# The last expert layer cut into 32 whole tiles and 11 pieces of 32 rows

## The chip, the cores and the metric

The program runs on one core of one Trainium2 chip. The metric is the device time of one execution in microseconds (us). The kernel before took 1338.82 us, the median of three runs (1337.71 to 1339.58).

## The reference

The reference is a language-model tower of two layers over 2 x 1024 tokens with 256 channels. Tokens are embedded (signs times scales). Each layer does `h = h + attention(norm(h))` and `h = h + experts(norm(h))`. Layer 0 has softmax attention with 16 heads and a mixture of 8 experts of width 256 plus a shared one. Layer 1 has a linear attention with Chebyshev features. Its mixture, around which everything here turns, is this:

```python
probs = softmax(x @ gate_w.T)                 # 2048 tokens, 8 experts
topw, sel = top_k(probs, 2);  topw = topw / topw.sum(-1)
gu = einsum('th,efh->etf', x, gate_up_w)      # 256 -> 2 x 1024
hact = gu[..., 1024:] * gelu(gu[..., :1024])
out = sum over the two chosen e of topw[e] * (hact[e] @ down_w[e].T)    # 1024 -> 256
```

Only the two chosen experts of a token have to be computed: 2 x 2048 = 4096 (token, expert) rows. All of it is float32.

## The kernel before

The stages follow one another: embedding and projections, attention of layer 0 (some 480 us), router and experts of layer 0, Chebyshev attention of layer 1 (to about 835 us), router of layer 1 (to about 890 us), experts of layer 1 (to the end). Each stage is written per engine; engines meet at semaphores, and each engine keeps the order that its program has. A stage's program starts once all engines have ended the one before.

**Router of layer 1** (`stage_router`, layer 1). VectorE makes softmax and the two choices, counts rows per expert with TensorE, gives each expert a number of tiles of 128 rows, rounded up (L987 to L992), and each row a slot (`find_slots`, L997 to L1005). With at most 7 tiles lost to rounding there are `NRT` = 32 + 7 = 39 tiles. `number_tiles` (L1029 to L1033, packed by L1021 to L1024) writes which expert each tile has; SyncE reads that (`tab_ready`) and loads the first tile's weights (L1176). The search (L1043 to L1066; TensorE at L1137) finds which row stands in each slot: `row_ids`.

**Experts of layer 1** (`stage_experts`, layer 1) is a loop over the 39 tiles with a head of 5 and a tail of 2 written out, and the rest in a hardware loop of four tiles a round. For tile j:

- GpSimd gathers its 128 rows from DRAM (L1158) and later adds the 128 results to the output in DRAM (L1301, a DMA that adds); each add waits for the one before (`added`).
- SyncE loads the expert's 2 MB of first weights, `mem.gu[j % 2]` (L1176), once the first product of tile j - 2 has ended, so each of the two buffers is refilled while the other is used. The second weights of all 8 experts lie in SBUF (`mem.dn`).
- TensorE runs, in program order: turn the rows of tile j + 1 (L1445, two transposes, which ScalarE copies out at L1355), the first product of tile j (L1464, 32 matrix products of 128 columns), the second product of tile j - 1 (L1490, 8 of 256 columns). A float32 product is two instructions in the trace, so these are 64 and 16.
- ScalarE takes the gelu of the gate half (L1348), VectorE multiplies it with the up half into `hT` (L1403), which frees the banks 1 to 4 of the first product, and scales the second product with the row's weight (L1423).

The first product of tile j + 1 writes the banks of tile j, so it waits for L1403 of tile j (`hact_ready`); the second product of tile j - 1 stands between the two:

```python
if not fixed(j) or j < n_tiles - 1:
    turn_rows(j + 1, (s + 1) % 4)
...
first_product(j, s % 2, of, r, u)
...
second_product(j - LAG, (s - LAG) % 2, of(-LAG))      # LAG = 1
```

## Time and profile before

| | before |
|---|---|
| median of three runs | 1338.82 us |
| profiled execution, and its span | 1336.13 us, 1334.2 us |
| TensorE busy | 1229.5 us (92%), mean granted clock 0.962 |
| VectorE, ScalarE, GpSimd busy | 705.1, 515.2, 232.9 us |
| moved by DMA | 157.64 MB |
| L1464, first product of the 39 tiles | 2496 instructions, 286.9 us busy |
| L1490, second product (both layers) | 780 instructions, 182.4 us busy |

The span runs from the first to the last instruction; the execution's own time is 1.9 us longer. Matrix products are pipelined, so a group's mean duration is longer than the distance from one to the next; distances come from the starts. A granted clock of 1.00 is 2.4 GHz and 0.50 is 1.2 GHz.

### The profile page before, as it was taken

The page shows a single profiled execution, that of the slowest core. Times are in us where ns is not written, and L with a number is a line of the kernel's source. Part 1 is how long each engine was busy: PE and PEld are TensorE (multiplying, and loading weights), DVE is VectorE, ACT ScalarE, POOL GpSimd, SP SyncE. Part 2 cuts the span into 40 slices and gives each one's busy share as a digit, 9 for nine tenths or more (in the row PEclk, how much of TensorE's full clock was granted, in tenths as well). Part 3 has the DMA queues.
Part 4 walks back from the last instruction along what each step waited for, and adds up shares of the span by engine and source line. Part 5 has one row for each costly group of instructions (what it writes and reads, how often), then busy time and mean ns, then how long its engine had stood idle before and what let it go on. Part 6 is the DMA issues. An engine that isn't in the chain of part 4 may idle for free. (4 is left out here: it accounts for less than half of the span.)

```text
span 1334.2 us, 22188 instructions
## 1 busy us (share of the span) xinstructions
PE 1229.5 (92%) x7596; PEld 746.2 (56%) x7597; DVE 705.1 (53%) x1386; ACT 515.2 (39%) x1001; POOL 232.9 (17%) x251
## 2 busy tenths in 40 slices
PE   3979999999999998899988998839999999999996
PEld 2612333323333254555545432539999999999995
DVE  6797888878888326666657597561111111111111
ACT  1517777767777744233325633411111111111110
POOL 5030000000000002265630000011222222222211
PEclk9969999999999999999998998959999999999998
DMA  4545302320300042222233000647666666666661
GB/s 126 169 138 156 58 16 36 50 41 12 49 2 3 1 171 68 61 82 72 85 114 116 1 2 2 257 164 255 215 213 215 219 220 225 223 224 225 216 211 12
DMA packets 49871, 157.64 MB, mean 118 GB/s; under 512 B 7938, under 2 KB 30018, under 8 KB 43524
## 3 DMA queue, kind: packets, MB, share of 16 engines
q1 hardware_dynamic: 37798, 134.39, 31.0%
q0 software_dynamic: 12000, 22.30, 7.8%
q8 instruction: 44, 0.72, 0.2%
q14 instruction: 29, 0.23, 0.1%
HBM read 133.90 MB, written 23.67 MB: 118 GB/s over the span
## 5 line engine op out<-in xcount | busy, mean ns | idle before, releaser
L574 DVE TENSOR_REDUCE NM<-banks 128x1 f32<-128x1024 f32 x256 | 300.5, 1218 | 60.8 <-PE banks L620 60.1
L554 ACT ACTIVATE arena<-banks 128x512 f32<-128x512 f32 x512 | 266.5, 603 | 99.8 <-PE banks L651 97.6
L1464 PE MATMUL banks<-arena 128*128 128x128 f32 x2496 | 286.9, 276 | 1.6 <-DMA arena<-in_gu 1.6
L1464 PEld LDWEIGHTS banks<-arena 128*128 128x128 f32 x2496 | 283.7, 193 | 1.9 <-issue 1.9
L1490 PE MATMUL banks<-arena 128*128 x780 | 182.4, 381 | 4.3 <-DVE arena L1418 1.8
L1403 DVE TENSOR_TENSOR arena<-arena,banks 128x1024 f32<-128x1024 f32 x39 | 47.7, 1222 | 253.9 <-PE banks L1464 253.9
L620 PE MATMUL banks<-arena 96*128 96x512 bf16 x512 | 168.6, 402 | 6.8 <-DVE NM L574 3.1
L651 PE MATMUL banks<-arena 99*128 99x512 bf16 x512 | 153.0, 384 | 4.1 <-issue 2.8
L1490 PEld LDWEIGHTS banks<-arena 128*128 128x128 f32 x780 | 142.1, 190 | 23.5 <-issue 7.4
L660 PE MATMUL banks<-arena 128*32 128x512 f32 x1024 | 145.6, 608 | 0.0
L1355 ACT ACTIVATE arena<-banks 128x256 f32<-128x256 f32 x78 | 29.5, 378 | 259.4 <-PE banks L1445 259.3
L1158 POOL DMA_INDIRECT arena<-rows,next_ids x70 | 68.6, 981 | 331.8 <-DVE next_ids L1382 315.6
L651 PEld LDWEIGHTS banks<-arena 99*128 99x128 bf16 x512 | 40.2, 97 | 131.1 <-DVE NM L574 73.4
L620 PEld LDWEIGHTS banks<-arena 96*128 96x128 bf16 x512 | 48.2, 98 | 111.2 <-ACT arena L554 46.1
L1348 ACT ACTIVATE arena<-banks 128x512 f32<-128x512 f32 x78 | 42.3, 594 | 130.4 <-PE banks L1464 130.4
L1455 PE MATMUL banks<-arena 128*128 x156 | 75.3, 605 | 0.0
L1423 DVE TENSOR_SCALAR arena<-banks,arena 128x256 f32<-128x256 f32 x39 | 18.9, 484 | 105.1 <-PE banks L1490 105.1
L1301 POOL DMA_INDIRECT out_rows<-arena x39 | 61.8, 1585 | 48.8 <-DVE arena L1423 38.4
L496 POOL CAST MP<-NM 128x16 bf16<-128x16 f32 x16 | 3.2, 198 | 252.7 <-DVE NM L574 252.7
L1158 POOL DMA_INDIRECT arena<-rows,row_ids x8 | 7.7, 963 | 225.2 <-POOLq L836 198.6
L1821 PE MATMUL banks<-arena 32*32 32x512 f32 x704 | 41.7, 625 | 5.1 <-ACT xT L1619 5.1
L1715 DVE SCALAR_TENSOR_TENSOR arena<-arena 128x1024 f32<-128x1024 f32 x32 | 37.4, 1219 | 13.7 <-ACT arena L1612 12.6
(187 smaller groups left out, 1158.6 us busy)
## 6 DMA issues: line engine op xcount, KB each, us to landing
arena<-in_gu SPq DMA_DIRECT2D x39, 2048.0 KB, 7.7
arena<-qk_parts SPq DMA_DIRECT2D x96, 128.0 KB, 5.6
arena<-in_dn SPq DMA_DIRECT2D x8, 1024.0 KB, 7.9
qk_parts<-arena SPq DMA_DIRECT2D x16, 384.0 KB, 3.0
arena<-in_w SPq DMA_DIRECT2D x1, 4608.0 KB, 18.3
rows<-xw SPq DMA_DIRECT2D x2, 2176.0 KB, 8.6
arena<-parts SPq DMA_DIRECT2D x8, 512.0 KB, 7.5
arena<-in_w SPq DMA_DIRECT2D x1, 2304.0 KB, 8.9
```

The costliest lines, as they stand in the source:

```text
L554: nc.scalar.activation(mem.e[:, u % 4, j * N:(j + 1) * N], mem.ps[:, pair_of(unit_mod(s, qb, u)).start + j, :], ACT.Exp).then_inc(exp_done, 1)
L574: nc.vector.tensor_reduce(mem.NM[:, qb, mb:mb + 1], mem.ps[:, pair, :], AX.XY, ALU.max, negate=True).then_inc(ms_free, 1)
L620: ins = nc.tensor.matmul(mem.ps[:, pair.start + kh, :], QO[0:KROWS, s, hh, q0:q0 + P], KO[0:KROWS, s, hh, kh * N:(kh + 1) * N], start=True ...
L651: nc.tensor.matmul(mem.ps[:, bank + j, :], KO[0:KMAX, s, hh, kc * P:(kc + 1) * P], QO[0:KMAX, s, hh, qb * N:(qb + 1) * N], start=True, sto ...
L660: ins = nc.tensor.matmul(mem.ps[32 * hh:32 * hh + 32, 6 + qb, :], mem.vst[:, s, kc, hh, :], mem.e[:, u % 4, j * N:(j + 1) * N], start=(kc ...
L1158: nc.gpsimd.indirect_dma_start(out=xg[:, s, :], out_offset=None, in_=mem.rows[layer], in_offset=bass.IndirectOffsetOnAxis(ap=ids.bitcast(U ...
L1301: nc.gpsimd.indirect_dma_start(out=acc, out_offset=bass.IndirectOffsetOnAxis(ap=meta[:, (s - LAG) % 4, NE:NE + 1].bitcast(U32), axis=0), i ...
L1348: ins = nc.scalar.activation(g[:, p, q * N:(q + 1) * N], mem.ps[:, GU[0] + q, :], ACT.Gelu)
L1403: nc.vector.tensor_tensor(hT[:, p, :, :].rearrange("p c t -> p (c t)"), g[:, p, :], mem.ps[:, GU[1]:GU[1] + 2, :].rearrange("p a b -> p (a ...
L1455: ins = nc.tensor.matmul(mem.ps[:, GU[p], :], xgT[:, p, k, :], w[:, k, :], start=(k == 0), stop=(k == KD - 1))
L1464: ins = nc.tensor.matmul(at, mem.gu[:, p, k, f * P:(f + 1) * P], xgT[:, p, k, :], start=(k == 0), stop=(k == KD - 1))
L1490: ins = nc.tensor.matmul(mem.ps[:, Y, 0:D], hT[:, p, c, :], w2[:, c, :], start=(c == 0), stop=(c == FT - 1))
```

## The change

The 4096 rows of layer 1 are cut into exactly 32 whole tiles of 128 rows and 11 pieces of up to 32 rows. Experts with the largest rests get a whole tile for the rest, until 32 are reached; the rests of the others become pieces. Four pieces form a "quad" (three quads, the twelfth place repeats the eleventh), and the four pieces of a quad are computed with one column group of 32 of TensorE's array each, with the weights as the moving operand.

- The number of instructions is fixed by the program, whatever the rows. All loops of the stage are written out; layer 0 keeps its own stage with its loop. The counting semaphore of VectorE's steps is shared by the stages.
- A pass (`PASS_AT`, eight of them, after tiles 1, 5, 9, 13, 17, 21, 25 and 28) computes 128 of the 1024 hidden columns for all three quads: `quad_up` (24 products of 256 columns, in sets of four), a gelu and a product per quad on ScalarE and VectorE, three transposes in the middle of tile i's second product, three copies on ScalarE, `quad_down` (12 products of 256 columns, summed over the passes in banks 5 and 6).
- In tile i of a pass, the second product of tile i stands in the pass, and is left out in the next round.
- The weights of a pass are 11 pieces of 128 x 768 float32 from a new array `units`, loaded by SyncE into buffers that earlier stages have left, four, four and three behind the loads for tiles i + 2 to i + 4.
- The router counts whole tiles and pieces on VectorE (`full_tiles_and_quarters`); the experts' numbers are worked out on GpSimd (`number_units`) and no longer on VectorE. The first two loads of `gu` and the first two gathers stand in the router's stage. The destinations of the rows are worked out on VectorE behind tile 0, and the rows' weights are kept for all tiles, with no copies of ids per tile.
- A quad's rows may go to the token's first or second choice; each quad is added twice, with the rows that are not meant sent to spare rows. The six adds stand behind that of tile 28.

```diff
+NFULL = TOP_K * T // P
+QUARTERS = 11
+NQUAD = -(-QUARTERS // 4)
+NR1 = NFULL + NQUAD
+UNIT = KD * 2 * P + D
+PASS_AT = (1, 5, 9, 13, 17, 21, 25, 28)
+FULL_WORDS = -(-NFULL // 4)
+N_TAB = FULL_WORDS + NQUAD
+MARK_1 = 32
...
+    def number_units(link):
+        nc.gpsimd.wait_ge(bases_ready, 1)
+        at_unit = units_at.rearrange("p (t b) -> p t b", b=2 * NE)
+        link(nc.gpsimd.tensor_scalar(mem.units[:, 0:NE], mem.bases[:, 0, :], 4.0, None, ALU.mult))
+        link(nc.gpsimd.tensor_tensor(at_unit, mem.const[:, K_UNIT:K_UNIT + 4 * N_TAB, None].broadcast_to(
+            [P, 4 * N_TAB, 2 * NE]), mem.units[:, None, :].broadcast_to([P, 4 * N_TAB, 2 * NE]), ALU.subtract))
+        link(nc.gpsimd.tensor_scalar(at_unit, at_unit, 0.0, None, ALU.is_ge))
+        for half in (NE, NE // 2, 2, 1):
+            link(nc.gpsimd.tensor_tensor(at_unit[:, :, 0:half], at_unit[:, :, 0:half], at_unit[:, :, half:2 * half], ALU.add))
+        of_tile, again = at_unit[:, :, 0], at_unit[:, :, 1]
+        link(nc.gpsimd.tensor_scalar(again, of_tile, NE + 0.5, -float(NE), ALU.is_gt, ALU.mult))
+        link(nc.gpsimd.tensor_tensor(again, of_tile, again, ALU.add))
+        link(nc.gpsimd.tensor_scalar(mem.of_tile[:, :], again, -1.0, None, ALU.add))
...
+                for i in range(2):
+                    load_gate_up(sp, mem, io, tile_expert(nc, sp, word, i), i)
...
+                number_units(step_counter(pool, unit_step, [0]))
+                pool.wait_ge(rows_out, 32)
+                pool.wait_ge(ids_ready, 2)
+                for j in range(2):
+                    gather_rows(nc, mem, mem.row_ids[:, j:j + 1], layer, j)
...
+            def full_tiles_and_quarters():
...
+                link(nc.vector.scalar_tensor_tensor(c128, count[:, :, None].broadcast_to([P, NE, NT]), 1.0 - P,
+                                                    j128[:, None, :].broadcast_to([P, NE, NT]), ALU.add, ALU.is_gt))
+                link(nc.vector.tensor_reduce(whole, c128, AX.X, ALU.add))
...
+                link(nc.vector.tensor_reduce(parts, c32, AX.X, ALU.add))
+                link(nc.vector.tensor_reduce(rank, above, AX.X, ALU.add))
+                link(nc.vector.tensor_scalar(grown, rank, mem.wholes[:, 0:1], NFULL - 0.5, ALU.add, ALU.is_lt))
...
+                link(nc.vector.tensor_tensor(ee, small[:, 0:2, None, :].broadcast_to([P, 2, NE, NE]),
+                                             lower[:, None, :, :].broadcast_to([P, 2, NE, NE]), ALU.mult))
+                link(nc.vector.tensor_reduce(mem.bases[:, :, :], ee, AX.X, ALU.add))
+                link(nc.vector.tensor_tensor(end, mem.bases[:, 0, :], full, ALU.add), False)
+                link(nc.vector.tensor_scalar(first_unit, mem.bases[:, 1, :], 4.0 * NFULL, None, ALU.add))
+                nc.vector.memset(mem.r2[:, 0:1], 0.0).then_inc(bases_ready, 1)
+                link(nc.vector.scalar_tensor_tensor(beyond, full[:, None, :].broadcast_to([P, NT, NE]), float(P), place,
+                                                    ALU.mult, ALU.is_le), False)
+                link(nc.vector.scalar_tensor_tensor(shift, first_unit, 0.25, end, ALU.mult, ALU.subtract))
+                link(nc.vector.tensor_tensor(beyond, beyond, shift[:, None, :].broadcast_to([P, NT, NE]), ALU.mult))
+                link(nc.vector.tensor_tensor(beyond, beyond, mem.bases[:, 0:1, :].broadcast_to([P, NT, NE]), ALU.add))
+                link(nc.vector.scalar_tensor_tensor(slotm, beyond, float(P), place, ALU.mult, ALU.add))
...
-            if layer == 1:
-                number_tiles()
-                nc.vector.memset(mem.r2[:, :], 0.0).then_inc(tab_ready, 1)
...
+def load_unit(engine, mem, io, e, c, u):
+    engine.dma_start(mem.unit[u], io["units"][bass.ds(e, 1), c, :, :].rearrange("o p n -> (o p) n")).then_inc(mem.units_in, 16)
...
+def stage_last_experts(nc, mem, io, sem):
...
+    XT, GATE, UP, Y = 0, 1, 3, 7
+    GQ, HQ = (1, 2, 3), (4, 1, 2)
...
+            def load_units(c, units):
+                if c >= 1:
+                    sp.wait_ge(q_down, NQUAD * c)
+                for u in units:
+                    load_unit(sp, mem, io, of_unit(4 * FULL_WORDS + u), c, u)
+            sp.wait_ge(mem.acc_in, 16 * (T // N + 1))
+            load_units(0, range(QUARTERS))
+            for i in range(2, NFULL):
+                sp.wait_ge(gu_ps, 2 * i - 2)
+                load_gate_up(sp, mem, io, of(i), i % 2)
+                for c in range(1, FT):
+                    late_by = i - 2 - PASS_AT[c - 1]
+                    if 0 <= late_by < 3:
+                        load_units(c, range(4 * late_by, min(4 * late_by + 4, QUARTERS)))
...
+            def add_rows(ids, rows):
+                if sent[0]:
+                    pool.wait_ge(added, 16 * sent[0])
+                pool.sem_inc(mem.may_add, 1)
+                nc.gpsimd.indirect_dma_start(
+                    out=out, out_offset=bass.IndirectOffsetOnAxis(ap=ids.bitcast(U32), axis=0),
+                    in_=rows, in_offset=None, compute_op=ALU.add).then_inc(added, 16)
+                sent[0] += 1
...
+            for i in range(NFULL + 1):
+                if 4 + i < NFULL:
+                    load(4 + i)
+                if i >= 1:
+                    pool.wait_ge(y_ready, i)
+                    add_rows(to_full[:, i - 1:i], y[:, (i - 1) % 4, :])
+                if i == PASS_AT[-1] + 1:
+                    pool.wait_ge(yq_ready, NQUAD)
+                    for v in range(NQUAD):
+                        for k in range(TOP_K):
+                            add_rows(to_quad[:, k, v:v + 1], yq[:, v, :])
+            pool.wait_ge(added, 16 * (TOP_K * NQUAD + NFULL))
...
+            def quad_gates(c):
+                for v in range(NQUAD):
+                    act.wait_ge(qup, NQUAD * c + v + 1)
+                    nc.scalar.activation(gq[:, v, :], mem.ps[:, GQ[v], 0:P], ACT.Gelu).then_inc(qg, 1)
+                for v in range(NQUAD):
+                    act.wait_ge(qT_ps, NQUAD * c + v + 1)
+                    nc.scalar.activation(hqT[:, v, :], mem.ps[:, HQ[v], 0:P], ACT.Copy).then_inc(qT_kept, 1)
...
+            def quad_products(c):
+                for v in range(NQUAD):
+                    dve.wait_ge(qg, NQUAD * c + v + 1)
+                    nc.vector.tensor_tensor(hq[:, v, :], gq[:, v, :], mem.ps[:, GQ[v], P:2 * P], ALU.mult).then_inc(qact, 1)
...
+            for i in range(NFULL):
+                dve.wait_ge(gu_ps, 2 * i + 2)
+                if i >= 2:
+                    dve.wait_ge(y_ps, i - 1)
+                dve.wait_ge(g_ready, 2 * i + 2)
+                nc.vector.tensor_tensor(hT[:, i % 2, :, :].rearrange("p c t -> p (c t)"), g[:, i % 2, :],
+                                        mem.ps[:, UP:UP + 2, :].rearrange("p a b -> p (a b)"),
+                                        ALU.mult).then_inc(hact_ready, 1)
+                if i >= 1 and i - 1 not in PASS_AT:
+                    scale(i - 1)
+                keep_weight(i)
+                if i == 0:
+                    destinations()
+                if i in PASS_AT:
+                    quad_products(PASS_AT.index(i))
+                    scale(i)
+                if i == PASS_AT[0]:
+                    keep_quarter_weights()
+                if i == PASS_AT[-1]:
+                    scale_quads()
+            scale(NFULL - 1)
...
+            def second_product(i, between=lambda: None):
+                pe.wait_ge(hact_ready, i + 1)
+                if i == 0:
+                    pe.wait_ge(mem.dn_in, 16 * NE)
+                if i >= 1:
+                    pe.wait_ge(y_ready, i)
+                dn = mem.dn[:, bass.ds(of(i), 1), :].rearrange("p o (c n) -> p (o c) n", c=FT)
+                for c in range(FT):
+                    if c == FT // 2:
+                        between()
+                    ins = nc.tensor.matmul(mem.ps[:, Y, 0:D], hT[:, i % 2, c, :], dn[:, c, :],
+                                           start=(c == 0), stop=(c == FT - 1))
+                ins.then_inc(y_ps, 1)
...
+            def quad_up(c):
+                i = PASS_AT[c]
+                pe.wait_ge(xqT_kept, NQUAD)
+                pe.wait_ge(mem.units_in, 16 * QUARTERS * (c + 1))
+                pe.wait_ge(hact_ready, i + 1)
+                for v in range(NQUAD):
+                    for k in range(KD):
+                        for q in range(4):
+                            ins = nc.tensor.matmul(mem.ps[32 * q:32 * q + 32, GQ[v], 0:2 * P],
+                                                   xqT[:, v, k, 32 * q:32 * q + 32],
+                                                   unit_of(v, q)[:, k * 2 * P:(k + 1) * 2 * P],
+                                                   start=(k == 0), stop=(k == KD - 1))
+                    ins.then_inc(qup, 1)
+            def quad_turn(c):
+                for v in range(NQUAD):
+                    pe.wait_ge(qact, NQUAD * c + max(v, 0) + 1)
+                    nc.tensor.transpose(mem.ps[:, HQ[v], 0:P], hq[:, v, :], mem.ident).then_inc(qT_ps, 1)
+            def quad_down(c):
+                for v in range(NQUAD):
+                    pe.wait_ge(qT_kept, NQUAD * c + v + 1)
+                    for q in range(4):
+                        ins = nc.tensor.matmul(sums_of(v)[32 * q:32 * q + 32, :], hqT[:, v, 32 * q:32 * q + 32],
+                                               unit_of(v, q)[:, KD * 2 * P:UNIT],
+                                               start=(c == 0 and v % 2 == 0), stop=(c == FT - 1), skip_group_check=True)
+                    ins.then_inc(q_down, 1)
+            turn_rows(0)
+            for i in range(NFULL):
+                if i + 1 < NFULL:
+                    turn_rows(i + 1)
+                first_product(i)
+                if i >= 1 and i - 1 not in PASS_AT:
+                    second_product(i - 1)
+                if i == 0:
+                    for v in range(2):
+                        turn_quad_rows(v)
+                if i == 1:
+                    turn_quad_rows(2)
+                if i in PASS_AT:
+                    c = PASS_AT.index(i)
+                    quad_up(c)
+                    second_product(i, lambda: quad_turn(c))
+                    quad_down(c)
+            second_product(NFULL - 1)
```

## Rows read from the trace of the kernel before

**Rows 1.** Windows: length; busy PE, PEld, DVE, ACT, POOL; PEclk, DMA share, GB/s.

```profile
1000.00:1100.00 100.00, 100.00 (x752) 95.56 (x752) 18.32 (x46) 13.22 (x27) 23.20 (x18) 1.00 0.68 216
```

**Rows 2.** The chain that ended last: start us, us, what.

```profile
949.57 0.22 PE banks L1445 x2
949.78 7.15 PE banks L1464 x64
956.93 3.46 PE banks L1490 x16
...
1057.99 7.15 PE banks L1464 x64
...
1323.62 1.55 POOL out_rows L1301
```

**Rows 3.** Timeline of one tile's other engines: start us, us, engine, line, operation.

```profile
1061.60 1.08 ACT L1348 ACTIVATE arena<-banks 128x512 f32<-128x512 f32 x2 [3.10 <-PE banks L1464]
...
1065.18 1.22 DVE L1403 TENSOR_TENSOR arena<-arena,banks 128x1024 f32<-128x1024 f32 x1 [6.27 <-PE banks L1464]
...
1068.93 0.38 ACT L1355 ACTIVATE arena<-banks 128x256 f32<-128x256 f32 x1 [6.24 <-PE banks L1445]
1069.05 0.48 DVE L1423 TENSOR_SCALAR arena<-banks,arena 128x256 f32<-128x256 f32 x1 [2.65 <-PE banks L1490]
```

**Rows 4.** Timeline of PE in the Chebyshev stage: column groups beside whole products.

```profile
763.47 3.70 PE L1780 MATMUL banks<-xT,arena 128*128 128x512 f32 x8 [0.55 <-DVE arena L1698]
767.10 4.94 PE L1797 MATMUL banks<-arena,xw 128*32 128x352 f32 x64
771.97 3.70 PE L1780 MATMUL banks<-xT,arena 128*128 128x512 f32 x8
```

**Rows 5.** Timeline of PE in the attention of layer 0.

```profile
303.37 1.06 PE L660 MATMUL banks<-arena 128*32 128x512 f32 x8
304.37 0.61 PE L651 MATMUL banks<-arena 99*128 99x512 bf16 x2
```

**Rows 6.** Timeline and windows (columns as in rows 1): PE behind two waits.

```profile
811.08 12.63 PE L1821 MATMUL banks<-arena 32*32 32x512 f32 x176 [3.98 <-ACT xT L1619]
...
906.27 5.93 PE L1464 MATMUL banks<-arena 128*128 128x128 f32 x51 [1.65 <-DMA arena<-in_gu]
...
812.80:817.00 4.20, 4.20 (x48) 1.22 (x40) 4.13 (x3) 1.06 (x2) 0.00 (x0) 0.50 0.00 0
...
906.00:910.00 4.00, 3.73 (x33) 3.77 (x34) 0.00 (x0) 0.00 (x0) 0.95 (x1) 1.00 0.84 336
```

**Rows 7.** DMA issues: what, queue, count, size of one, median us to landing.

```profile
arena<-in_gu SPq DMA_DIRECT2D x39, 2048.0 KB, 7.7
...
arena<-in_b SPq DMA_DIRECT2D x1, 2048.0 KB, 15.5
```

**Rows 8.** Timeline of the router of layer 1.

```profile
873.65 0.17 DVE L986 COPY small<-banks 128x8 f32<-128x8 f32 x1 [0.48 <-PE banks L1130]
...
875.01 0.29 DVE L997 SCALAR_TENSOR_TENSOR scratch<-small,banks 128x128 f32<-128x128 f32 x1
...
879.12 0.09 DVE L1029 MEMSET tf<- 128x42 f32 x1
...
881.78 1.44 DVE L1049 TENSOR_TENSOR arena<-arena,const 128x1248 bf16<-128x1248 f32 x1
...
883.00 0.37 SPq L1176 DMA_DIRECT2D arena<-in_gu  x1
...
890.72 0.99 POOL L1158 DMA_INDIRECT arena<-rows,row_ids  x1 [198.56 <-POOLq L836]
```

**Rows 9.** Groups of GpSimd's instructions: count, busy us, mean ns.

```profile
L876 POOL TENSOR_TENSOR h<-h,arena 128x4096 f32<-128x4096 f32 x1 | 8.8, 8849 | 63.9 <-DVE xw L157 63.9
...
L500 POOL CAST MP<-mr 128x16 bf16<-128x16 f32 x16 | 3.2, 198 | 1.0
```

**Rows 10.** The adds to the output (L1301), from issue to landing.

```profile
DMA to landing us min/median/max: 3.6/3.8/4.1
```

532 lines of the change are left out of this document (335 added, 197 removed).

## The prediction, made before the changed kernel was run

> **What bounds the kernel now.** I read the chain that ended last first. In the experts of layer 1 the reader is to see only TensorE in it: two transposes 0.22 us, first product 7.15, second product 3.46, and again [rows 2]. Ten tiles later the same piece starts at 1057.99 instead of 949.78, so a tile takes 108.21 / 10 = 10.82 us, the plain sum of the three: nothing waits. The windows say the same: TensorE busy 100.00 of 100 us at a granted clock of 1.00, the DMA engines at 0.68, the other engines under a quarter [rows 1]. So a tile that goes is worth its whole 10.82 us, and whatever TensorE does instead counts in full.
>
> **What goes.** 39 tiles become 32: 7 x 10.82 = 75.7 us.
>
> **What a pass adds on TensorE.** A product of 256 columns as two instructions costs 3.46 / 8 = 0.433 us, so 0.216 an instruction [rows 2]. Four products in four column groups cost as much as one if they overlap. The Chebyshev stage does this: 64 instructions of 352 columns, 128*32, take 771.97 - 767.10 = 4.87 us [rows 4]. Sixteen in a row would take 16 x 0.216 x 352 / 256 = 4.75, so the overlap is whole but for 0.12. Hence per pass `quad_up`: 3 quads x 2 halves x 2 instructions x 0.216 = 2.60 us; `quad_down`: 3 x 2 x 0.216 = 1.30; three transposes at 0.11: 0.33.
>
> A change between whole and column-group shapes costs something. In the attention eight instructions of 512 columns in four groups take 304.37 - 303.37 = 1.00 us from start to the next kind [rows 5], against 2 x 0.216 x 2 = 0.86: 0.14. The 0.12 above is one change or two; the eight whole products beside them take 767.10 - 763.47 = 3.63 instead of 8 x 0.432 = 3.46 [rows 4], 0.17. I take 0.15 a change (bounds 0 and 0.3); a pass has four, into and out of `quad_up` and `quad_down`: 0.60.
>
> The Trainium skill ("TensorEngine Tiling (Array Packing)", Key Properties) says that changing the tiling mode drains TensorE, which speaks against eight passes cut into the tiles. The trace agrees and puts it at about 0.15 us. If a change were free, the sum would be 8 x 0.60 = 4.8 us lower.
>
> Sum of the pass itself: 2.60 + 1.30 + 0.33 + 0.60 = 4.83 us.
>
> **The wait that a pass makes.** The first product of tile i + 1 may not start before L1403 of tile i has emptied its banks. L1403 starts 0.04 us behind the first product and takes 1.22 [rows 2, 3]; today the second product of 3.46 us covers it. After a pass that cover is spent: tile i's second product stood in the pass, so in the round after it nothing but two transposes lies between two first products. TensorE then waits about 0.04 + 1.22 + 0.06 - 0.22 = 1.10 us (0.06 is my estimate of the way from VectorE to TensorE). That is 5.93 us a pass, 8 x 5.93 = 47.4 us. Queued behind the waiting first product is all of TensorE, and on ScalarE the next gelu.
>
> The pass's own chain I cost at nothing. The third quad's columns are done 2.60 us after the pass begins; a gelu of 128 columns (under the 0.38 us that 256 columns take at L1355 [rows 3]) and a product of 128 on VectorE (estimate 0.3) follow, so about 0.8 us; TensorE meanwhile has half of tile i's second product, 1.73 us. The three copies behind the transposes, 3 x 0.3 us, lie under the other half. If both covers failed by their whole length it would be 0.5 to 1 us a pass, 4 to 8 us in all.
>
> Writing out the loop I cost at nothing: the head of five tiles, already written out, and the loop have the same period [rows 2], with fetches and register reads hidden under 7 us of products.
>
> **The weights of the pieces.** 11 x 128 x 768 x 4 bytes = 4.33 MB a pass, 34.6 MB in all, against 7 x 2.1 = 14.7 MB saved. Four tiles and a pass last 4 x 10.82 + 5.93 = 49.2 us. The four tiles need 0.68 x 43.3 = 29.4 us of the DMA engines [rows 1], so 19.8 are left for 4.33 MB: 218 GB/s would do. The loads of `gu` reach 2.10 MB / 7.7 us = 272 with all their latency [rows 7]. So they fit on average. SyncE issues them behind `gu`, so `gu` for the third tile after a pass queues behind four pieces; by the same rate it is there about 2 to 4 us early. Tightest is the last pass, only three tiles after the one before: its last three pieces are asked for two products ahead, about 14 us, behind 3.7 MB. I put 1 us there (0 to 4).
>
> **Start of the stage.** VectorE's five steps from L986 to L997 take 875.01 - 873.65 = 1.36 us [rows 8]; the new counting is some 23 steps, about half of them without a wait, estimated 4.6 us: +3.2. `number_tiles`, 881.78 - 879.12 = 2.66 us [rows 8], leaves VectorE's path; the search's end is one step shorter. The ids come within 0.3 us of before. The experts' numbers are now on GpSimd: 2.15 ns an element for two operands (8849 / 4096) and 0.2 us for a small step [rows 9] make about 8 us for its 17 steps (704 elements in the largest), so the first load leaves near 886.7 instead of 883.00 [rows 8]. It needs 7.7 us [rows 7], until 894.4, and two loads now lie ahead of the first gather, which was issued at 890.72 with the queue empty. I expect tile 0 some 1.2 us later (-1 to +5). Tile 1 no longer waits for its own load, but the L1403 wait ends nearly as late (the 1.65 us of [rows 6]). In front of pass 0 stand two transposes and a copy more: 0.7.
>
> **The end.** From the end of the last pass, tiles 29 to 31 take 0.22 + 7.15 + 1.10 + 0.22 + 7.15 + 3.46 + 7.15 + 3.46 + 0.9 + 3.73 = 34.5 us, and the last add is issued 1.3 us behind that, as before (its issue today: 1323.62 [rows 2]). GpSimd meanwhile has nine adds in a chain, each waiting for the one before: 9 x (3.8 + 0.3) [rows 10] = 36.9 us. So the adds end about 1.0 us later than TensorE would ask (0 to 4: at the slowest landing, 4.1, it is 3.7).
>
> **The sum.** -75.7 + 47.4 + 0.7 + 1.2 + 1.0 + 1.0 = -24.4 us. On the profiled execution, 1336.13 (span 1334.2 and 1.9 around it), that is 1311.7. The median of the runs shown is 2.7 above the profiled one, so I say 1338.8 - 24.4 = 1314.4, rounded to 1314.
>
> **Rivals.**
>
> 1. *The pieces' weights become the bound; slower.* One load in the trace does only 2.10 MB / 15.5 us = 135 GB/s (`in_b`, [rows 7]). At that rate a pass's 4.33 MB need 32 us beside the 29.4: four tiles and a pass last 61.5 us, in all 8 x 61.5 + 4 = 496 against 39 x 10.82 = 422, so about 1413. It decides from the point where 52 us are reached, a rate under about 190 GB/s. Against it: that load is a broadcast to 128 partitions, the pieces are rows of 3 KB. Chance 6%.
>
> 2. *The clock falls with each pause.* After a wait of 3.98 us the next products ran at 0.50 for about 6 us, which costs 3 us [rows 6]. If a pause of 1.1 us did that, 8 x 3 = 24 us would be lost: about 1338, no change. Against it: after a wait of 1.65 us the window stands at 1.00 [rows 6]. Chance 5%.
>
> 3. *The column groups overlap less, or the pass's chain shows.* The covers named above fail by 1 us a pass, or three groups' worth of overlap comes from four: 3.90 x 4 / 3 - 3.90 = 1.3 us a pass. Either gives 8 to 10 us: about 1324; both 1333. Against it: both stages with column groups show four. Chance 14%. The Trainium skill ("TensorE: Matmul & The Clock Gate", Part 3, Measured speedup against the span model) states 3.07 for four row groups and 2.38 for three column groups; by 3.07 it would be an estimated 9.4 us more. The trace here shows whole overlap.
>
> 4. *The covers are better than I think.* No cost for the changes, no wait behind a pass, none of the small terms: 8 x 4.23 - 75.7 = -42, about 1297. Against it: the program's order. Chance 6%.
>
> That the change doesn't do what it says is hardly open: the number of instructions doesn't hang on the rows.
>
> **How the numbers follow.** My forecast has 69%, with its own range 1306 to 1322 (changes at 0 or 0.3: 4.8 either way; start, end and last pass: -4 to +10). The range for 8 in 10 takes in rival 3 and half of the faster one, and a margin for both halves of rival 3 together: 1300 to 1331. 0.2%, or 2.7 us, is what a measurement here can tell from no change. Faster: 69 + 14 + 6 and a little of the second, 90%; same 4%; slower 6%.
>
> **What would show it.** L1464 with 2048 instructions; tiles without a pass still 10.82 us apart; a pass of 4.8 us beside its tile; a wait of about 1.1 us of TensorE for L1403's successor in every second round after a pass, eight times; the windows at 1.00; DMA share near 0.8. The prediction is wrong if TensorE waits for a piece's weights or for `gu` more than once or twice, if the clock is under 1.00 between 920 us and the end, or if the sets of four lie further apart than 0.216 us.

## The result and the profile after

The median falls from 1337.96 us (10 runs) to 1333.59 (10 runs): the ratio is 0.9967, with a 95% interval of 0.9955 to 0.9979. That is 4.4 us, where 24 had been forecast.

The first question is in which stretch the other 20 us are. I cut each trace at four instructions: the first product of the projection with which layer 1's router begins (L732 before, L744 after), the first product of tile 1, the last scaling on VectorE, and the last add to the output.

| stretch, us | before | after | change | forecast |
|---|---|---|---|---|
| router to first product of tile 1 (836.01, 906.27; 842.37, 924.74) | 70.3 | 82.4 | +12.1 | +1.2 and 0.7 |
| tile 1 to last scaling (1322.31; 1315.77) | 416.0 | 391.0 | -25.0 | -27.3 |
| last scaling to last add (1323.62; 1325.81) | 1.3 | 10.0 | +8.7 | +1.0 |
| sum | | | -4.2 | -24.4 |

The sum agrees with the medians. The two profiled executions don't: their spans are 1334.2 and 1335.9, since the one of after reaches the router 6.4 us later; the experiments come back to that.

The windows of after answer [rows 1], with the same columns:

```profile
1000.00:1100.00 100.00, 97.63 (x817) 88.44 (x816) 16.04 (x30) 14.66 (x36) 20.61 (x16) 1.00 0.79 279
```

TensorE is idle 2.37 us of 100, the clock stands at 1.00, and the DMA share is the 0.8 of the forecast. TensorE's timeline over four tiles and a pass answers [rows 2] (start, us, engine, line, operation, output and inputs, shape, count, in brackets the idle time ahead and what ended it; L1799 is the first product, L1815 the second, L1831 `quad_up`, L1840 `quad_turn`, L1846 `quad_down`):

```profile
994.21 7.31 PE L1799 MATMUL banks<-arena 128*128 128x128 f32 x64
1001.36 0.38 PE L1778 MATMUL banks<-const,arena 128*128 128x128 f32 x2
1002.93 7.38 PE L1799 MATMUL banks<-arena 128*128 128x128 f32 x64 [1.19 <-DVE arena L1752]
...
1013.82 7.31 PE L1799 MATMUL banks<-arena 128*128 128x128 f32 x64
...
1024.64 7.31 PE L1799 MATMUL banks<-arena 128*128 128x128 f32 x64
1031.79 3.62 PE L1815 MATMUL banks<-arena 128*128 x16
1035.34 1.27 PE L1831 MATMUL banks<-h,arena 128*32 128x256 f32 x17
...
1038.06 1.99 PE L1815 MATMUL banks<-arena 128*128 x8
1039.89 0.49 PE L1840 MATMUL banks<-const,arena 128*128 128x128 f32 x3
1040.22 1.89 PE L1815 MATMUL banks<-arena 128*128 x8
1042.05 0.83 PE L1846 MATMUL banks<-h,arena 128*32 128x256 f32 x9
...
1043.75 2.51 PE L1799 MATMUL banks<-arena 128*128 128x128 f32 x21
```

Two tiles without a pass are 1024.64 - 1013.82 = 10.82 us apart, as before. Four tiles and a pass last 1043.75 - 994.21 = 49.54 us, 49.2 forecast: the pass costs 49.54 - 4 x 10.82 = 6.26. In it TensorE is idle 1.19 us where the wait was forecast, but the wait costs more than its idle time. The round with the wait takes 1002.93 - 994.21 = 8.72 from product to product, where 7.15 and 0.22 [rows 2] make 7.37: 1.35 more, since without a wait a product starts 0.22 behind the two transposes, before their 0.38 are over. The next round takes 1013.82 - 1002.93 = 10.89, another 0.07. So the wait costs 1.42 and the pass's own work 6.26 - 1.42 = 4.84. `quad_up` takes 1038.06 - 1035.34 = 2.72, the turns 0.33, `quad_down` 1.43 up to the next tile's transposes.

The loss at the start is in the timeline of the router's end (all engines, after; this answers [rows 8]):

```profile
880.00 0.17 DVE L1037 COPY small<-banks 128x8 f32<-128x8 f32 x1 [0.47 <-PE banks L1230]
...
884.13 1.38 POOL L858 TENSOR_TENSOR arena<-const,units 128x704 f32<-128x704 f32 x1
884.24 1.41 DVE L1084 TENSOR_TENSOR arena<-arena,bases 128x128 f32<-128x128 f32 x1
885.60 1.98 POOL L860 TENSOR_SCALAR arena<-arena 128x704 f32<-128x704 f32 x1
...
886.01 0.50 DVE L1091 TENSOR_TENSOR mask<-mask,scratch 128x128 f32<-128x128 f32 x1
...
896.23 0.23 POOL L876 CAST tab<-arena 128x11 int32<-128x11 f32 x1
897.55 1.02 SPq L1281 DMA_DIRECT2D arena<-in_gu  x2
898.83 0.18 DVE L1159 TENSOR_SCALAR row_ids<-arena 128x35 int32<-128x35 int32 x1
899.83 1.08 POOL L1258 DMA_INDIRECT arena<-rows,row_ids  x1 [3.38 <-DVE row_ids L1159]
901.21 0.96 POOL L1258 DMA_INDIRECT arena<-rows,row_ids  x1 [0.30 <-issue]
...
909.66 0.66 PE L1778 MATMUL banks<-const,arena 128*128 128x128 f32 x2 [11.37 <-PEq L878]
...
911.34 9.36 PE L1799 MATMUL banks<-arena 128*128 128x128 f32 x64
...
924.03 0.66 PE L1786 MATMUL banks<-const,arena 128*128 128x128 f32 x4 [3.34 <-DMA arena<-rows,row_ids]
```

Counted from the copy of the counts (L1037, before L986 at 873.65), the loads of `gu` leave at 17.55 us where they left at 9.35 [rows 8]. The row numbers come at 898.83, 18.8 behind the copy (15.9 before). The two gathers are issued beside two loads of 2 MB and land in 7.2 and 8.0 us, where the first gathers of before landed in 2.8. Then no engine computes until 909.5, and TensorE's first transposes wait for L878, the end of the router's block. That line's own view (engine queue, operation, count, ns least/median/most) says who holds the block:

```profile
L878 POOLq DRAIN  x2: 5604/7448/9293, 551.5 to 900.1; - x2
```

GpSimd's drain of layer 1 takes 9.29 us from 900.1. Behind it the gathers of the pieces' rows are issued beside 4 MB of the pieces' weights, and TensorE waits 3.34 us more for them ahead of tile 1. So the 12.1 us are three things: the row numbers come 2.9 later, from there to the first product of tile 0 it takes 12.5 us in place of 5.8, and from that product to tile 1's 13.4 in place of 11.0.

The loss at the end is in the timeline of the adds (L1623) and the last scaling (L1734); it answers the last row of [rows 2]:

```profile
1280.73 1.55 POOL L1623 DMA_INDIRECT out_rows<-arena  x1 [5.49 <-DVE arena L1734]
1285.28 1.55 POOL L1623 DMA_INDIRECT out_rows<-arena  x1 [3.00 <-DMA out_rows<-arena]
1289.81 1.55 POOL L1623 DMA_INDIRECT out_rows<-arena  x1 [2.98 <-DMA out_rows<-arena]
1298.26 1.55 POOL L1623 DMA_INDIRECT out_rows<-arena  x1 [6.90 <-DMA out_rows<-arena]
...
1315.77 0.48 DVE L1734 TENSOR_SCALAR arena<-banks,arena 128x256 f32<-128x256 f32 x1 [4.01 <-PE banks L1815]
...
1325.81 1.55 POOL L1623 DMA_INDIRECT out_rows<-arena  x1 [3.01 <-issue]
```

From tile 28's add at 1280.73 the six adds of the pieces and those of tiles 29 to 31 follow one another, 4.6 us apart, once 8.45 (the last load of `gu` was on its way then). TensorE and VectorE are through at 1316.25 and the chain is not.

### The profile page after: what moved, and what is told of

Same layout as the page of the kernel before. It is cut to its first block and busy times, and to the rows that moved or that the text cites. A ratio compares the mean times of both kernels' runs of the same rounds, so it can differ in the third digit from the quotient of the medians.

```text
span 1335.9 us, 21998 instructions
## 1 busy us (share of the span) xinstructions
PE 1203.4 (90%) x7628; PEld 696.0 (52%) x7629; DVE 703.0 (53%) x1341; ACT 517.7 (39%) x1031; POOL 237.8 (18%) x264
## 5 line engine op out<-in xcount | busy, mean ns | idle before, releaser
L566 ACT ACTIVATE arena<-banks 128x512 f32<-128x512 f32 x512 | 266.6, 602 | 102.7 <-PE banks L663 100.7
L1799 PE MATMUL banks<-arena 128*128 128x128 f32 x2048 | 236.5, 277 | 9.5 <-DVE arena L1752 9.5
L1799 PEld LDWEIGHTS banks<-arena 128*128 128x128 f32 x2048 | 233.4, 193 | 11.3 <-ACT arena L1656 11.2
L632 PE MATMUL banks<-arena 96*128 96x512 bf16 x512 | 172.4, 411 | 4.8 <-DMA arena<-qk_parts 2.9
L1752 DVE TENSOR_TENSOR arena<-arena,banks 128x1024 f32<-128x1024 f32 x32 | 39.1, 1221 | 243.3 <-PE banks L1799 243.3
L1815 PE MATMUL banks<-arena 128*128 x512 | 118.0, 381 | 0.8 <-DVE arena L1734 0.8
L1815 PEld LDWEIGHTS banks<-arena 128*128 128x128 f32 x512 | 94.2, 190 | 15.7 <-issue 4.5
L1258 POOL DMA_INDIRECT arena<-rows,row_ids x36 | 35.4, 982 | 308.5 <-DVE arena L1709 262.0
L1680 ACT ACTIVATE arena<-banks 128x512 f32<-128x512 f32 x64 | 34.7, 594 | 120.4 <-PE banks L1799 120.4
L1488 PE MATMUL banks<-arena 128*128 x156 | 75.3, 605 | 0.0
L1623 POOL DMA_INDIRECT out_rows<-arena x38 | 60.0, 1580 | 52.8 <-DMA out_rows<-arena 22.2
L1656 ACT ACTIVATE arena<-banks 128x256 f32<-128x256 f32 x32 | 12.3, 385 | 145.6 <-PE banks L1778 145.6
L1734 DVE TENSOR_SCALAR arena<-banks,arena 128x256 f32<-128x256 f32 x32 | 15.5, 484 | 82.3 <-PE banks L1815 76.7
L1506 PE MATMUL banks<-arena 128*128 x156 | 41.2, 387 | 3.4 <-DVE arena L1455 2.2
```

The costliest lines, as they stand in the source:

```text
L566: nc.scalar.activation(mem.e[:, u % 4, j * N:(j + 1) * N], mem.ps[:, pair_of(unit_mod(s, qb, u)).start + j, :], ACT.Exp).then_inc(exp_done, 1)
L632: ins = nc.tensor.matmul(mem.ps[:, pair.start + kh, :], QO[0:KROWS, s, hh, q0:q0 + P], KO[0:KROWS, s, hh, kh * N:(kh + 1) * N], start=True ...
L1488: ins = nc.tensor.matmul(mem.ps[:, GU[p], :], xgT[:, p, k, :], w[:, k, :], start=(k == 0), stop=(k == KD - 1))
L1506: ins = nc.tensor.matmul(mem.ps[:, Y, 0:D], hT[:, p, c, :], w2[:, c, :], start=(c == 0), stop=(c == FT - 1))
L1623: nc.gpsimd.indirect_dma_start(out=out, out_offset=bass.IndirectOffsetOnAxis(ap=ids.bitcast(U32), axis=0), in_=rows, in_offset=None, compu ...
L1752: nc.vector.tensor_tensor(hT[:, i % 2, :, :].rearrange("p c t -> p (c t)"), g[:, i % 2, :], mem.ps[:, UP:UP + 2, :].rearrange("p a b -> p ...
```

## Experiments

The runs, with the same three stretches of each trace. Differences below are to the changed kernel, 1333.59 us. The runs were made in three series, in which the kernel before had medians of 1337.27, 1336.79 and 1339.6 us, so a difference of medians across series is uncertain by 2 to 3 us; the ratios are to the kernel before in the same series, and the stretches are of one trace each.

| run | median us | to tile 1 | middle | end |
|---|---|---|---|---|
| changed kernel | 1333.59 | 82.4 | 391.0 | 10.0 |
| gathers_later | 1330.14 | 79.1 | 391.0 | 10.9 |
| gu1_later | 1333.64 | 80.9 | 392.2 | 10.8 |
| units_on_vector | 1332.44 | 79.1 | 391.0 | 10.9 |
| start_clear | 1326.71 | 76.2 | 391.2 | 10.1 |
| passes_early | 1337.50 | 81.6 | 391.8 | 13.8 |
| spread_adds | 1334.28 | 82.4 | 391.5 | 12.0 |
| adds_together | 1326.56 | 82.9 | 392.7 | 1.6 |
| both_ends | 1318.35 | 75.7 | 391.9 | 1.3 |
| spread_down | 1351.15 | 82.6 | 404.2 | 12.5 |
| both_down | 1308.40 | 76.2 | 381.3 | 1.4 |

### The start: gathers_later, gu1_later, units_on_vector

One edit in each of three kernels. All gathers behind the end of the router's block:

```diff
-                pool.wait_ge(rows_out, 32)
-                pool.wait_ge(ids_ready, 2)
-                for j in range(2):
-                    gather_rows(nc, mem, mem.row_ids[:, j:j + 1], layer, j)
...
-            for j in (2, 3):
+            for j in range(4):
```

> The first two gathers stand in the experts' stage again; nothing else is changed. Theory A (GpSimd's drain at the end of the router's stage waits for its own gathers, so the stage ends at 909.5 instead of 900): the stage ends within 1 us of the row ids (about 900 on the time axis of the changed kernel), GpSimd's drain is under 1 us, and SyncE's loads of the pieces begin near 900.5 instead of 910.4. The first product still waits for its rows, which now land behind the two 2 MB loads and the pieces: TensorE's first product 0 to 3 us earlier than 911.3. Theory B (the stage's end waits for SyncE's two loads to land): the end stays at 909.5 and the first product comes 2 to 3 us later, as the gathers are issued only then.

Only one load of `gu` in the router, the second at the head of the experts' stage:

```diff
-                for i in range(2):
-                    load_gate_up(sp, mem, io, tile_expert(nc, sp, word, i), i)
+                load_gate_up(sp, mem, io, tile_expert(nc, sp, word, 0), 0)
...
+            load_gate_up(sp, mem, io, of(1), 1)
             load_units(0, range(QUARTERS))
```

> The load for tile 1 is issued first thing in the experts' stage instead of in the router's. Theory A (the gathers land late because they share the queue with 4 MB, and the drain waits for them): with 2 MB ahead the drain is 3 to 5 us shorter, the first product starts 3 to 5 us earlier against the router's start; tile 1 then waits for its own load, so the first product of tile 1 gains only 0 to 3 us. Theory B (the drain has nothing to do with the loads): the drain stays at 9.3 us. Whole time: 0 to 4 us less than the changed kernel.

The numbering of the units on VectorE, ahead of the search (its 17 steps with `nc.vector` in place of `nc.gpsimd`):

```diff
-                number_units(step_counter(pool, unit_step, [0]))
...
-                nc.vector.memset(mem.r2[:, 0:1], 0.0).then_inc(bases_ready, 1)
+                number_units(link)
```

> The numbers of the experts are worked out on VectorE right behind the bases, with the same 17 steps, instead of on GpSimd beside VectorE. Theory A (VectorE and GpSimd slow each other down: a 128x128 product of VectorE took 1.41 us instead of 0.29 beside GpSimd's work, a step of GpSimd over 44 elements 1.41 us): the 17 steps take 4 to 6 us on VectorE instead of 12.7, the slowed steps go back to 0.29 and 0.17, the first loads leave 6 to 8 us earlier against the router's start, the row ids come 2 to 3 us later; first product 3 to 6 us earlier. Theory B (those steps are slow for their operands, not for the neighbour): the product stays at 1.41 us and the ids come 5 us later.

Measured: ratios to the kernel before 0.9935 (0.9913 to 0.9957), 0.9966 (0.9948 to 0.9984) and 0.9964 (0.9945 to 0.9984). The drains of GpSimd, layer 0's and layer 1's, in gathers_later; layer 1's is the least, 0.33 us:

```profile
L878 POOLq DRAIN  x2: 331/3028/5725, 547.0 to 891.6; - x2
```

The same line in gu1_later, where layer 1's is the most, 6.36 us with one load ahead of the gathers:

```profile
L878 POOLq DRAIN  x2: 5705/6034/6362, 547.8 to 896.2; - x2
```

So the drain lasts until the gathers have landed, and they land late since the loads of `gu` lie ahead. Taking the gathers out of the block gains 3.3 us and no more, for they still queue: the first is issued at 895.36 beside loads issued at 892.91, and TensorE's first transposes follow at 902.76. Delaying tile 1's load gains 1.5 at the start and loses 1.2 behind it: tile 1's first product comes behind a wait of 4.64 us, the granted clock is 0.63 from 919 to 923, and the product takes 8.54 us instead of 7.31. The drain is 2.9 us shorter, where 3 to 5 had been expected. With the numbering on VectorE and GpSimd idle, VectorE's other steps have their usual length (units_on_vector), the loads leave 7.3 us earlier, the row numbers come 2.7 later, and tile 0 starts 2.9 earlier, a little under the 3 to 6 expected:

```profile
886.94 0.29 DVE L1082 TENSOR_TENSOR arena<-arena,bases 128x128 f32<-128x128 f32 x1
...
888.23 0.17 DVE L1092 CAST slots<-arena 128x16 int32<-128x16 f32 x1
```

In the changed kernel the first of these took 1.41 us (L1084, above), beside an L858 of GpSimd that ended 0.14 us ahead of it. The Trainium skill ("SBUF — State Buffer", Who interferes with whom) says that a VectorE instruction with two SBUF inputs contends with a GpSimd instruction that reads SBUF. This pair agrees. How long the one holds up the other differs from pair to pair: L1091, with two inputs as well, took 0.50 us (0.29 alone) and ended 1.07 us ahead of the L860 beside which it ran.

### start_clear: the three together, and the weights behind the rows

```diff
             sp.wait_ge(mem.acc_in, 16 * (T // N + 1))
+            sp.wait_ge(rows_in, 16 * NQUAD)
             load_units(0, range(QUARTERS))
```

with the numbering on VectorE and all gathers behind the block.

> The stage's start alone: VectorE numbers the units itself ahead of the search (GpSimd works beside nobody), all gathers are issued after the stage boundary, and SyncE loads the pieces' weights only when the three gathers of the pieces' rows have landed. Theory A (the 12 us of the start are three things in a row: VectorE and GpSimd slow each other, GpSimd's drain at the stage boundary waits for its two gathers, the pieces' gathers land behind 4 MB of weights): from the copy of the counts to the first product of tile 1 44.7 us in the changed kernel become 36 to 38 (32.6 before), so 1325 to 1327. Theory B (the start waits for the two loads of 2 MB and the search, whatever the order): 42 or more, 1331 to 1333.

Measured: 1326.71 us, ratio 0.9935 (0.9916 to 0.9954) to the kernel before. From the copy of the counts to tile 1 it takes 38.5 us: just over theory A's 36 to 38, and far from B's 42. The trace says A; the times alone do not set this run apart from gathers_later, whose ratio is the same, and what the third edit gives by itself has no run. The gathers now find the DMA engines empty (timeline):

```profile
895.77 1.00 POOL L1253 DMA_INDIRECT arena<-rows,row_ids  x1 [204.50 <-POOLq L877]
...
898.64 0.69 PE L1774 MATMUL banks<-const,arena 128*128 128x128 f32 x2 [4.84 <-DMA arena<-rows,row_ids]
...
900.44 9.50 PE L1795 MATMUL banks<-arena 128*128 128x128 f32 x64
```

It is 2.9 us from there to the transposes, and the pieces' rows are there when tile 1 begins. Of the 12.1 us 5.9 are left, about what the numbering now takes on VectorE (880.67 to 886.14 in units_on_vector, 5.5 us, where GpSimd took 883.79 to 896.46).

### The end: passes_early and spread_adds

passes_early moves the last three passes only:

```diff
-PASS_AT = (1, 5, 9, 13, 17, 21, 25, 28)
+PASS_AT = (1, 5, 9, 13, 17, 20, 23, 26)
```

> The last passes stand behind tiles 20, 23 and 26 instead of 21, 25 and 28. Theory A (the end waits for the chain of ten adds, 4.55 us each, that starts with the last pass): the chain has 22 us more, so the last add is issued 0.8 us behind the last scaling as before the change; 8 to 9 us less than the changed kernel. Rival (the last adds are slow for another reason, such as their spare rows): the last adds still follow each other at 4.55 us and the end moves by less than 3 us. If the pieces' weights come late with three tiles between passes, TensorE waits up to 3 us at each of three passes, which would show at the first product in column groups.

spread_adds moves them further (1, 5, 8, 11, 14, 18, 21, 24) and sends one add of the pieces behind each tile's:

```diff
-                if i == PASS_AT[-1] + 1:
-                    pool.wait_ge(yq_ready, NQUAD)
-                    for v in range(NQUAD):
-                        for k in range(TOP_K):
-                            add_rows(to_quad[:, k, v:v + 1], yq[:, v, :])
+                for _ in range(QUAD_ADDS.get(i, 0)):
+                    v, k = next(quad_adds)
+                    pool.wait_ge(yq_ready, NQUAD)
+                    add_rows(to_quad[:, k, v:v + 1], yq[:, v, :])
```

> One edit of two halves, both at the end: the passes run after tiles 1, 5, 8, 11, 14, 18, 21 and 24, and the six adds of the pieces go out one behind each of the adds of tiles 24 to 29 instead of all in a row behind that of tile 28. Theory A (the end is a queue of adds: each takes 4.55 us in a chain, and from tile 28's add on nine more must follow one another while TensorE needs only 35 us): the last add starts 0.8 us after the last scaling as in the kernel before, the end falls by 7 to 9 us, the time is 1325 to 1327 (changed kernel: 1333.6). Theory B (single adds are slow since they share the DMA engines with the loads of 2 MB: 8.45 us instead of 4.55): two adds a tile, one of them slow, don't fit in 10.8 us, the chain stays behind, the last add is still more than 4 us late, 1330 or more. Theory C (passes three tiles apart want weights faster than they come): waits of TensorE of several us ahead of the pieces' first products, 1332 or more.

Measured: 1337.50 and 1334.28 us, ratios 1.0009 (0.9992 to 1.0027) and 0.9975 (0.9956 to 0.9994). Both ends got longer, 13.8 and 12.0 us. The adds in passes_early:

```profile
1264.09 0.99 POOL L1258 DMA_INDIRECT arena<-rows,row_ids  x1 [14.26 <-DVE arena L1709]
1265.38 1.59 POOL L1623 DMA_INDIRECT out_rows<-arena  x1 [0.30 <-issue]
1272.00 1.57 POOL L1623 DMA_INDIRECT out_rows<-arena  x1 [5.03 <-issue]
1280.43 1.55 POOL L1623 DMA_INDIRECT out_rows<-arena  x1 [6.87 <-DMA out_rows<-arena]
1288.27 1.55 POOL L1623 DMA_INDIRECT out_rows<-arena  x1 [6.29 <-DMA out_rows<-arena]
1292.90 1.55 POOL L1623 DMA_INDIRECT out_rows<-arena  x1 [3.08 <-DMA out_rows<-arena]
```

While loads run an add is followed by the next after 8.43 and 7.84 us, behind them after 4.6. The chain also began later than I had reckoned: tile 26's result was scaled at 1253.07, but GpSimd's order puts the gather for tile 31 (1264.09, behind a wait for VectorE) ahead of its add (1265.38). Counted from the router the chain began 10.7 us earlier than in the changed kernel, not 22, and it has two adds more. In spread_adds six intervals from 1240.16 to 1287.81 have 47.65 us, 7.9 on average and up to 10. Two adds of that length don't fit in a tile of 10.82, so a chain that is begun this much earlier isn't done earlier. My theory that the count of adds in the tail decides fell in this form: how many must follow one another counts, an early one is dearer, and it is not issued as soon as its rows are ready.

### adds_together

The three adds of first choices touch no row of the output twice, nor do those of second choices. Each four of pieces gets spare rows of its own (128 more each, behind the result), and three adds go out at a time:

```diff
-                    for v in range(NQUAD):
-                        for k in range(TOP_K):
-                            add_rows(to_quad[:, k, v:v + 1], yq[:, v, :])
+                    for k in range(TOP_K):
+                        for v in range(NQUAD):
+                            add_rows(to_quad[:, k, v:v + 1], yq[:, v, :], v == 0)
```

> The end alone: each of the three fours of pieces gets spare rows of its own, so that the three adds of first choices touch no row twice and neither do the three of second choices; they are issued three at a time, and only the fourth and what follows waits for a landing. Theory A (the end is six landings too many in a chain, one after another): from tile 28's add on seven... counted as two landings of the pieces and three of tiles instead of nine, the last add starts 0.8 us after the last scaling, 7 to 9 us earlier, 1325 to 1327. Theory B (it is the amount that the adds move, at the rate at which the DMA engines accumulate, whatever the order): three in flight land one after the other 4.5 us apart as before, the end stays, 1332 or more.

Measured: 1326.56 us, ratio 0.9902 (0.9875 to 0.9929) to the kernel before. The adds of the pieces and the last one:

```profile
1283.13 1.55 POOL L1623 DMA_INDIRECT out_rows<-arena  x1 [3.02 <-DMA out_rows<-arena]
1284.98 1.55 POOL L1623 DMA_INDIRECT out_rows<-arena  x1 [0.30 <-issue]
1286.84 1.55 POOL L1623 DMA_INDIRECT out_rows<-arena  x1 [0.30 <-issue]
1296.72 1.55 POOL L1623 DMA_INDIRECT out_rows<-arena  x1 [8.32 <-DMA out_rows<-arena]
...
1315.16 1.55 POOL L1623 DMA_INDIRECT out_rows<-arena  x1 [3.05 <-DMA out_rows<-arena]
```

The first three take 13.59 us, with the load of `gu` beside them, the next three 9.37 (1306.09 - 1296.72). In the changed kernel three in a row from 1285.28 took 17.54 and the next three 13.77. The chain ends 1.6 us behind the last scaling (1313.58) instead of 10: theory A.

The Trainium skill ("DMA: Bandwidth & Descriptors", Anatomy of one DMA) puts the fixed cost of a DMA that GpSimd issues at about 2.0 us, most of it the wait for the write's receipt, and bytes over 436 GB/s on top: an estimate of 2.3 us for 128 rows of 1 KB. No add lands in under 3.6 [rows 10], so the measurement decides on the size; that three in flight cost less than three in a row agrees.

### both_ends

start_clear and adds_together in one kernel.

> The clear start (7 us off in its run) and the adds three at a time together. If start and end are two separate losses: 7 and 7 to 9 us off 1333.6, 1317 to 1320, close to the 1314 that was forecast for the change. If the end only absorbs what the start gives (the chain of adds is bound by something that does not move with TensorE): 1325 or more.

Measured: 1318.35 us, ratio 0.9848 (0.9825 to 0.9871) to the kernel before, 15.2 us under the changed kernel: 6.9 and 7.0 in the two runs alone make 13.9. By the ratios it is 15.9 against 4.3 and 8.7. Either way the two losses are separate and add up, within what the measurements can tell, and with them mended the time is 4 us from the forecast.

### The middle: spread_down and both_down

TensorE's eight waits of 1.19 us were in the forecast. Can they be covered? spread_down is spread_adds with the down products behind the next tile's first product, the pieces' weights asked for a tile later, six and five at a time, and the first add of the pieces a tile later, two at once:

```diff
                     second_product(i, lambda: quad_turn(c))
-                    quad_down(c)
+                if i - 1 in PASS_AT:
+                    quad_down(PASS_AT.index(i - 1))
...
-                    late_by = i - 2 - PASS_AT[c - 1]
-                    if 0 <= late_by < 3:
-                        load_units(c, range(4 * late_by, min(4 * late_by + 4, QUARTERS)))
+                    late_by = i - 3 - PASS_AT[c - 1]
+                    if 0 <= late_by < 2:
+                        load_units(c, [range(0, 6), range(6, 11)][late_by])
```

> The kernel with the adds spread, and the down products of a pass moved behind the next tile's first product, where TensorE waits 1.19 us for VectorE's product in each of the eight passes; the next weights of the pieces are asked for one tile later, six and five at a time. Theory A (the wait is only uncovered, since no second product stands there): the down products of 1.3 us cover it, TensorE's wait for that line goes from 9.5 us to under 1.5, and the time falls by 7 to 9 us against the kernel with the adds spread alone: about 1318. Theory B (the weights, asked for 8.7 us later and in larger groups, come late: pieces or tiles wait for them instead): the gain is lost, 1325 or more.

Measured: 1351.15 us, ratio 1.0109 (1.0079 to 1.0138). Theory B. TensorE's waits in it (line, releaser, us, times, longest):

```profile
PE banks L1832 <- issue: 18.6, 5, 4.3
```

Two windows around one of its passes (columns as in [rows 1]):

```profile
1010.00:1020.00 10.00, 6.17 (x42) 5.23 (x44) 1.86 (x3) 0.00 (x0) 2.16 (x2) 0.94 1.03 399
1020.00:1030.00 10.00, 10.00 (x90) 7.75 (x83) 1.34 (x4) 1.83 (x7) 0.42 (x1) 0.89 0.40 145
```

The waits for L1753 are gone, but TensorE stands ahead of `quad_up` (L1832) while the DMA engines are full, and a moment later they are at 0.40: the loads come bunched and late. Behind this pause of 3.83 us the granted clock averages 0.89, between the levels 1.00 (2.4 GHz) and 0.50 (1.2 GHz). It fell behind four of the five pauses (3.31 to 4.26 us) and stood at 1.00 behind the fifth (3.21), as it did behind the 3.34 us ahead of tile 1 in the changed kernel. This is the forecast's second rival, at longer pauses; behind the eight of 1.19 us it does not happen.

both_down is both_ends with the same move for all passes but the last, passes at 1, 5, 9, 13, 17, 21, 25 and 29, and the weights a tile later in fours:

```diff
-PASS_AT = (1, 5, 9, 13, 17, 21, 25, 28)
+PASS_AT = (1, 5, 9, 13, 17, 21, 25, 29)
...
-                    late_by = i - 2 - PASS_AT[c - 1]
+                    late_by = i - 3 - PASS_AT[c - 1]
...
-                    quad_down(c)
+                    if c == FT - 1:
+                        quad_down(c)
+                if i - 1 in PASS_AT[:-1]:
+                    quad_down(PASS_AT.index(i - 1))
```

> The same, with the down products of all passes but the last moved behind the next tile's first product, passes four tiles apart throughout (the last after tile 29), and the pieces' next weights asked for one tile later, at most four beside one load of 2 MB. Theory A (the wait of 1.19 us for VectorE's product in each pass is only uncovered): seven waits go, 7 to 8 us off the kernel with both ends mended, less up to 2 for the later last pass: 1310 to 1313. Theory B (weights asked for a tile later come late even four tiles apart): waits of TensorE ahead of the pieces' first products appear, 1318 or more.

Measured: 1308.40 us (5 runs), ratio 0.9776 (0.9754 to 0.9799) to the kernel before: 31.2 us under its median in the same series, 1339.6. Theory A, and 1.6 us better than its 1310. Its windows, and the first products at either end of four tiles and a pass:

```profile
1000.00:1100.00 100.00, 100.00 (x842) 91.46 (x841) 16.04 (x30) 15.75 (x38) 23.17 (x18) 1.00 0.79 293
```

```profile
961.49 7.31 PE L1799 MATMUL banks<-arena 128*128 128x128 f32 x64
...
1009.61 7.31 PE L1799 MATMUL banks<-arena 128*128 128x128 f32 x64
```

TensorE does not stand still. Four tiles and a pass last 48.12 us (961.49 to 1009.61), 1.42 less than the 49.54 above: the whole price of the wait, 1.35 and 0.07, as read there. Seven such waits make 9.9 us, and 1318.35 - 1308.40 is 9.95. A pass without the wait costs 48.12 - 4 x 10.82 = 4.84.

### before_again: where the 6.4 us ahead of the router come from

> The kernel before once more, for a second trace. Theory A (the 6.4 us by which the changed kernel's profile reaches the second router later come from the run, not from the change: code ahead of it is the same): the router's first product starts somewhere between 835 and 841 us, where the traces of five kernels with the same code ahead of it put it between 837.7 and 842.4. Theory B (the change delays the stages ahead of it): 835.5 to 836.5 again.

Measured: 1335.83 us in one run, and the router's first product at 835.70:

```profile
835.70 2.61 PE L732 MATMUL banks<-arena,xT 128*128 128x256 f32 x11 [1.49 <-PEq L1251]
```

That number lies in both ranges, so this run does not decide between the theories. The spread of the others says more. The eleven traces with the changed code start this product at 833.57 (spread_adds), 835.19 (start_clear), 836.01 (both_down) and so on up to the 842.37 of after: code that is the same ahead of the router reaches it 8.8 us apart. The two of the kernel before (836.01 and 835.70) lie inside. After's profile is the latest of all, and its execution the longest of its ten. So most of the 6.4 us are that execution's. The mean of the eleven is 837.5; whether the 1.7 us over the kernel before are more than chance, two traces can't tell, and that stays open.

## Why the prediction was wrong, step by step

**The start failed most.** It was put at 1.2 us (-1 to +5), with 0.7 for what stands in front of pass 0, and measures 12.1. The ids were to come within 0.3 us of before. Counted without GpSimd they do: in units_on_vector 21.5 us less 5.5 of numbering is 16.0, before 15.9. But the two engines stood in each other's way, and they came 2.9 late. GpSimd's numbering was put at 8 us and took 12.7, so the loads left 8.2 us later instead of 3.7. And I named that "two loads now lie ahead of the first gather" and gave it 1 us: behind the loads the gathers landed in 7.2 and 8.0 us instead of 2.8, and I did not ask what waits for them at the end of the block. At L878 all engines stood, not tile 0 alone, so the gathers of the pieces' rows were issued late too, behind weights: from the row numbers to tile 1 these two cost 6.8 and 2.4 us.

**The end was mis-sized.** The forecast had nine adds in a chain at 3.8 + 0.3 [rows 10], 36.9 us. The nine intervals from 1280.73 to 1325.81 make 45.08: eight of 4.58, and one of 8.45 beside a load. The landing itself is as forecast, 3.7 to 4.0 us in the chain's last seven adds and 7.7 beside the load; but the turn of a chain, issue to issue, is 0.8 longer than the landing and not 0.3. [rows 10] holds landings that nobody waited for, and no turn. The bound (0 to 4) was taken from the slowest landing of those, 4.1, though the adds now met loads at a DMA share of 0.8.

**The pass was right in its mechanism and in its work; its wait was mis-sized.** 4.83 us of work were forecast, and 4.84 are measured, in the changed kernel and in both_down. The sets of four lie 0.216 us apart and the turns take 0.33, as forecast; the rest, 4.84 - 4.23 = 0.61, is 0.15 for each of four changes of shape, as forecast. The wait was put at 1.10; TensorE is idle 1.19, but each wait costs 1.42, since the overlap of transposes and product is lost with it. Eight times 0.32 are 2.6 us. The last pass, put at 1.0 for late weights, waited 0.32 for them. Writing out the loop cost nothing: tiles are 10.82 us apart. Middle: -25.0 instead of -27.3.

**The rivals.** The pieces' weights did not bound the kernel (the only wait at L1831 that no engine explains is the 0.32 us), but in spread_down, asked for a tile later, they did. The clock did not fall at 1.19 us: it stands at 1.00 from 925 to 1316. The column groups overlap whole. What did happen, two losses at the edges of the stage that together (20.8 us) come near the gain inside (25.0), was none of the rivals; the range ended at 1331 and the median is 1333.6.

## What to carry to other kernels

A gain inside a loop is computed from its period; what the change costs at the loop's two edges has to be followed as closely, instruction by instruction, with the question which barrier each new transfer holds up. A chain of dependent DMAs is priced by its turn, issue to issue and beside the loads that will then run, not by a landing that nobody waited for. Where such transfers could be kept to different rows, sending them together was worth 7 us here; starting them sooner gave nothing. And a wait of a pipelined engine can cost more than the idle time that the profile shows: 1.42 us for 1.19 here.

## What was not expected of the hardware

- A block's end waits for GpSimd's drain, and the drain for its gathers in flight: 9.29, 6.36 and 0.33 us with two loads ahead, one, and no gathers.
- The same 128x128 step of VectorE took 1.41 us beside GpSimd and 0.29 alone, a cast of 128x16 0.74 and 0.17.
- Accumulating adds in a chain follow 4.6 us apart behind the loads and 7 to 10 beside loads of 2 MB; three in flight need 8.06 us in both_down (1273.61 to 1281.67), where the last load had been issued at 1257.77.
